# Loading the first operands in pieces, rounding W1 earlier, and moving one addition in a three-layer CIN kernel

## The edit

There are three edits. The first loads are cut smaller and reordered: the first two tiles of each half of W0 come ahead of the second piece of xr, the remaining five tiles behind it, and the last three tiles of xr come as two and one; VectorE folds the first two tiles of W0 as soon as they are there and makes the second group of products before it folds the rest. ScalarE rounds the first part of W1 before it waits for the first chunk's layer 0 and its relu, and the second part before it copies x3 for the second chunk (before, both came behind that copy). GpSimd's addition of the layer 0 and 1 outputs to their sum stands after step 4 of an iteration where it stood after step 1.

```diff
@@ sync @@
             load_x3(0)
             sp.dma_start(xr[:, 0:GROUP, :], xr_rows[0, :, 0:GROUP, :]).then_inc(xr_first, 16)
-            sp.dma_start(stage[:, 0:TILES[0], :], w0a).then_inc(w0_in, 16)
-            sp.dma_start(stage[:, TILES[0]:2 * TILES[0], :], w0b).then_inc(w0_in, 16)
+            sp.dma_start(stage[:, 0:GROUP, :], w0a[:, 0:GROUP, :]).then_inc(w0_first, 16)
+            sp.dma_start(stage[:, TILES[0]:TILES[0] + GROUP, :], w0b[:, 0:GROUP, :]).then_inc(w0_first, 16)
             sp.dma_start(xr[:, GROUP:wide, :], xr_rows[0, :, GROUP:wide, :]).then_inc(xr_in[0], 16)
-            load_shifted(0, 1)
+            sp.dma_start(stage[:, GROUP:TILES[0], :], w0a[:, GROUP:TILES[0], :]).then_inc(w0_in, 16)
+            sp.dma_start(stage[:, TILES[0] + GROUP:2 * TILES[0], :], w0b[:, GROUP:TILES[0], :]).then_inc(w0_in, 16)
+            sp.dma_start(xr[:, wide:wide + GROUP, :], xr_rows[0, :, wide:wide + GROUP, :]).then_inc(xr_third, 16)
+            sp.dma_start(xr[:, wide + GROUP:TILES[0], :], xr_rows[0, :, wide + GROUP:TILES[0], :]).then_inc(xr_in[1], 16)
@@ vector, make @@
+                elif layer == 0 and isinstance(i, int) and i < 0 and g == 2:
+                    dve.wait_ge(xr_third, 16)
@@ vector @@
-            make(-1, first, 1)
-            dve.wait_ge(w0_in, 32)
-            for t0, t1 in ((0, GROUP), (GROUP, TILES[0])):
+            def fold(t0, t1):
                 dve.tensor_tensor(stage[:, folded + t0:folded + t1, :], stage[:, t0:t1, :],
                                   stage[:, TILES[0] + t0:TILES[0] + t1, :], ALU.add).then_inc(w0_folded, 1)
-            for s in range(first + 1, first + 4):
-                make(-1, s, 1)
+
+            make(-1, first, 1)
+            dve.wait_ge(w0_first, 32)
+            fold(0, GROUP)
+            make(-1, first + 1, 1)
+            dve.wait_ge(w0_in, 32)
+            fold(GROUP, TILES[0])
+            make(-1, first + 2, 1)
+            make(-1, first + 3, 1)
@@ scalar @@
+            def round_first(k):
+                t0, t1 = W1_HALVES[k]
+                act.wait_ge(w1_in[k], 16)
+                round_weights(1, [g for g in ORDER if t0 <= GROUP * g < t1])
+
+            round_first(0)
             act.wait_ge(bias_in, 16)
             act.wait_ge(group_used, groups_over(-1, C_LAST))
...
+            round_first(1)
             copy_x3(-1, groups_over(-1, C_LAST))
-            for k, (t0, t1) in enumerate(W1_HALVES):
-                act.wait_ge(w1_in[k], 16)
-                round_weights(1, [g for g in ORDER if t0 <= GROUP * g < t1])
@@ gpsimd, iteration @@
-                    if s == 1 and not (number and i < 1):
+                    if s == 4 and not (number and i < 1):
                         add_first(i - 1)
```

More of the change, by code:

```diff
@@ L231, in cin_kernel @@
         xr_in = [sem(f"xr_in{g}") for g in range(2)]
-        xr_first = sem("xr_first")
+        xr_first, xr_third = sem("xr_first"), sem("xr_third")
+        w0_first = sem("w0_first")
         x3_in = sem("x3_in")
```

## The computation

```python
def _cin(x, Ws, bs):                     # x: 512 x 39 x 16, hidden 128, 128, 128
    F0 = x.shape[1]
    h = x
    outs = []
    n = len(Ws)
    for i, (W, b) in enumerate(zip(Ws, bs)):
        L = W.shape[-1]
        Fk = h.shape[1]
        Wr = W.reshape(F0, Fk, L)
        z = jnp.einsum('bfd,bgd->bfgd', x, h)
        cur = jax.nn.relu(jnp.einsum('bfgd,fgl->bld', z, Wr) + b[None, :, None])
        if i != n - 1:
            h = cur[:, :L // 2]
            direct = cur[:, L // 2:]
        else:
            direct = cur
        outs.append(direct)
    return jnp.concatenate(outs, axis=1).sum(-1)
```

## The kernel as it stood

| | before |
|---|---|
| time, median of 3 runs (lowest to highest) | 568.4 us (567.83 to 568.78) |
| the profiled execution: its time / its span | 569.13 us / 567.3 us |
| TensorE busy / granted clock | 559.6 us (99%) / 1.00 |
| VectorE, GpSimd, ScalarE busy | 534.4 (94%), 515.7 (91%), 389.5 us (69%) |
| TensorE's waits that the trace names: filler operand at the start, GpSimd's zl, the W0 fold | 1.3, 1.2, 1.2 us |

### Profiler output for the unedited kernel

The page is one execution under the profiler, slowest core; times in us unless marked ns, Lnnn a source line. Parts: engine busy times, 40 slices in busy tenths (PEclk is TensorE's granted clock), DMA queues, the critical chain, the costliest instruction groups (busy, mean ns, idle before and its releaser), DMA issues.

```text
span 567.3 us, 7654 instructions
## 1 busy us (share of the span) xinstructions
PE 559.6 (99%) x2013; PEld 374.8 (66%) x2013; DVE 534.4 (94%) x484; ACT 389.5 (69%) x517; POOL 515.7 (91%) x336
## 2 busy tenths in 40 slices
PE   8999999999999999999999999999999999999997
PEld 3445676767666676776766667676676766666665
DVE  4679999999999999999999999999999999999984
ACT  2354786967769676776967768586776967667562
POOL 2287999999999999999999999999999999999984
PEclk9999999999999999999999999999999999999999
DMA  8995991937739185581937639194672918540001
GB/s 316 425 412 219 422 420 60 348 143 248 270 99 355 64 316 202 195 317 70 325 128 281 236 134 341 50 339 172 226 290 81 362 76 285 215 149 0 1 2 37
DMA packets 21103, 122.41 MB, mean 216 GB/s; under 512 B 2400, under 2 KB 3552, under 8 KB 8928
## 3 DMA queue, kind: packets, MB, share of 16 engines
q1 hardware_dynamic: 21088, 122.24, 57.6%
HBM read 121.70 MB, written 0.52 MB: 215 GB/s over the span
## 4 chain that ended last, share of the span: by engine, by line
PE 85%; DMA 5%; POOL 3%; issue 3%; ACT 2%; DVE 1%; SPq 0%; POOLq 0%; ACTq 0%; DVEq 0%
PE acc L689 85%; DMA xr<-in_xr_rows 5%; POOL zl L589 2%; POOL wl L576 1%; DVE z L381 1%; ACT zh L468 1%; ACT h_in L478 0%; POOL sum L603 0%; DVE zv L381 0%; ACT direct L482 0%; DVE sum L440 0%; ACT x3p L496 0%; POOL wh L570 0%; PE acc L727 0%; SPq L312 0%
## 5 line engine op out<-in xcount | busy, mean ns | idle before, releaser
L589 POOL TENSOR_TENSOR zl<-z,zh 128x512 fp32r<-128x512 f32 (+1 forms) x273 | 461.4, 1726 | 21.7 <-ACT zh L468 21.5
L381 DVE TENSOR_TENSOR z<-xb,h_in 128x1024 f32<-128x1024 f32 x259 | 306.2, 1215 | 11.8 <-issue 5.5
L468 ACT ACTIVATE zh<-z 128x512 fp32r<-128x512 f32 (+1 forms) x273 | 216.5, 798 | 109.3 <-DVE z L381 93.6
L689 PE MATMUL acc<-zh,wh 128*128 128x512 f32 x546 | 283.2, 523 | 1.5 <-POOL zl L589 1.2
L689 PE MATMUL acc<-zl,wh 128*128 128x512 f32 x531 | 209.2, 394 | 0.0
L689 PE MATMUL acc<-zh,wl 128*128 128x512 f32 x500 | 196.9, 394 | 0.0
L689 PE MATMUL acc<-z,wn 128*128 128x512 f32 x334 | 170.3, 591 | 0.0
L689 PEld LDWEIGHTS acc<-zh,wh 128*128 128x128 f32 x546 | 102.6, 188 | 69.9 <-issue 39.8
L689 PEld LDWEIGHTS acc<-zh,wl 128*128 128x128 f32 x500 | 94.1, 188 | 53.7 <-issue 40.6
L689 PEld LDWEIGHTS acc<-zl,wh 128*128 128x128 f32 x531 | 99.6, 188 | 22.9
L468 ACT ACTIVATE zh<-zv 128x1024 fp32r<-128x1024 f32 (+1 forms) x91 | 87.2, 958 | 38.6 <-DVE zv L381 36.4
(11 more groups left out here) (36 smaller groups left out, 84.9 us busy)
## 6 DMA issues: line engine op xcount, KB each, us to landing
xb<-in_x_rows SPq DMA_DIRECT2D x80, 1024.0 KB, 6.3
xr<-in_xr_rows SPq DMA_DIRECT2D x15, 1024.0 KB, 5.4
xr<-in_xr_rows SPq DMA_DIRECT2D x16, 768.0 KB, 4.6
x<-in_x_rows SPq DMA_DIRECT2D x16, 256.0 KB, 3.2
xb<-in_w SPq DMA_DIRECT2D x2, 768.0 KB, 12.3
xr<-in_xr_rows SPq DMA_DIRECT2D x2, 512.0 KB, 5.4
xb<-in_w SPq DMA_DIRECT2D x2, 512.0 KB, 10.5
xb<-in_w0a SPq DMA_DIRECT2D x1, 448.0 KB, 5.3
```

Source lines behind the costliest of these rows:

```text
L381: dve.tensor_tensor(to, xs[0:rw, t0:t0 + n, :], h[layer][0:rw, :].unsqueeze(1).to_broadcast([rw, n, B]), ALU.mult).then_inc(z_made, 1)
L468: act.activation(zh[0:rw, zh_at(slot):zh_at(slot) + k, :], src, ACT.Copy).then_inc(zh_ready, 1)
L589: pool.tensor_tensor(zl[0:rw, slot, 0:p, :], z[0:rw, slot, 0:p, :], hi.bitcast(F32), ALU.subtract).then_inc(pool_split, 1)
L689: mm = pe.matmul(into[:], w, zz, start=first and k == order[0] and m == 0, stop=last and k == order[-1] and m == len(terms) - 1)
```

## Expected

The prediction took the load queue to bound the opening and TensorE the rest from 64.31 us. To 568.4 us it added 0.45 us for the addition and about 0.1 for the queue, less perhaps 0.1: 568.9 us, range 567.5 to 569.7.

## On the chip

Change in run time: +0.16%.

The changed kernel takes 569.24 us (median of 22 runs, 568.23 to 570.17) against 568.15 us before (22 runs). The ratio is 1.0016, with a 95% interval of 1.001 to 1.0022: about 0.9 us slower. The profiled executions differ by 0.5 us in their spans (567.8 against 567.3 us).

What follows compares the result with a forecast made beforehand.

Steps and rivals of the forecast that it cites:

- a time within 0.2% of the kernel before: Whole kernel: the middle of three forecast cases, neither faster nor slower by over 0.2%, given a chance of 0.69.
- The opening's gain would not reach the end: Opening: TensorE, arriving earlier, would wait for products of the second chunk's xr, still landing at about 30.9 us.
- layer 0 would end 0.5 to 1 us sooner: Opening: early first W0 tiles would remove most of TensorE's 1.17 us wait for the fold.
- The addition costs 1.28 - 0.83 = 0.45 us: First looped iteration: GpSimd's 1.28 us addition, less 0.83 us idle before 58.23 us, delays the subtraction ending at 64.26 us.
- Later iterations have TensorE as the limit and hide it: Loop after its first iteration: TensorE sets the time, so the moved addition adds no cost there.
- TensorE as the limit, and the opening as all that could change: From 64.31 us the chain of waits lies on TensorE alone for 424.94 us, so only the opening can change.
- less perhaps 0.1 somewhere at the end: End of the kernel: a possible gain of 0.1 us, subtracted in the forecast sum.
- The queue: about 0.1 us: Load queue in the opening: smaller pieces make it slower by an estimated 0 to 0.4 us, entered as about 0.1.
- The rounding holds nobody up: Rounding W1 earlier frees ScalarE and GpSimd where neither holds anybody up; no size given.

## Review

### Why the prediction was nearly right in time, and where its reasons were not

The main cause of the 0.9 us is GpSimd's addition, moved three steps on, which costs some 0.48 us by the traces; moved by itself it made the kernel slower by a ratio of 1.0013 (1.0004 to 1.0022). It costs in one place, the last chunk. There it lets GpSimd idle for 0.83 us and then takes 1.29 us in front of the subtractions of layer 1; TensorE waits for one of them, layer 1 ends late, and VectorE's idle time before the last layer grows: it is 2.66 to 2.69 us in the five profiles with the addition at its old place there, and 3.15 or 3.16 us in the three with it moved (eight kernels were profiled: before, after, and six with parts of the change). In a looped chunk VectorE still has products for layer 0 of the next chunk to make while layer 1's relu is done; in the last chunk there is no next one, and VectorE waits. With the addition moved in the last chunk alone the ratio was 1.0007 (0.9999 to 1.0016), and with it moved everywhere but there 0.9998 (0.9989 to 1.0006).

The same eight profiles show where time is won or lost at all. From VectorE's first product for the second chunk to its first product for the last chunk they take 474.9 to 475.2 us, whatever was changed. From there to the end they take 61.3 us with the addition at its old place in the last chunk, and 61.7 or 61.8 us with it moved. So a delay of the opening passes through to the end, a delay of GpSimd and TensorE by some 0.4 us in the loop does not, and the moved addition costs behind the start of the last chunk alone.

- **The time.** 568.9 us was forecast, 569.24 us came; a time within 0.2% of the kernel before was the likeliest case and came true. That the two times lie so close is in part luck: the forecast added 0.45 us to 568.4 us, a median of 3 runs, where 22 runs of the kernel before gave 568.15 us, and the measured change, about 0.9 us, is twice the forecast one.
- **The opening's gain would not reach the end.** Right. Layer 1 began 0.23 us earlier and TensorE gave it back in a 0.24 us wait at 39.45 us, since the second chunk's xr came no earlier. The forecast that layer 0 would end 0.5 to 1 us sooner was too high, it ended 0.24 us sooner: the wait for the whole fold was traded for one of 1.31 us for the second part of it.
- **The addition costs 1.28 - 0.83 = 0.45 us.** The number fits, the place was wrong, and with it a reason. The sum was made for the first looped iteration, where the addition fills 0.83 us of idle time at its new place. In the last chunk the idle times are others (0.83 us at the old place, where nothing fills it, and 0.21 us behind the new one), so that the cost there, 0.48 us, comes so near to 0.45 us is luck. The step that failed is "Later iterations have TensorE as the limit and hide it", by which the 0.45 us of the first looped iteration would stay to the end and the last chunk would cost nothing. TensorE does resume 0.47 us late at 64.78 us (0.36 us without the 0.11 us by which the second chunk's xr came later in that profile), but nothing follows from it: VectorE paces the loop and never saw it. Between 66 and 484 us its only waits are thirteen of some 0.4 us for ScalarE's rounding of its own product, and none for TensorE or GpSimd. Waits of VectorE (us in total, times, longest us), kernel before and then kernel after:

```profile
DVE zh L391 <- ACT zh L468: 5.5, 13, 0.4
```

```profile
DVE zh L397 <- ACT zh L479: 5.4, 13, 0.4
```

- VectorE's product of the fourth chunk's xr starts 0.11 us later than before, which is just the lateness of the load at 30.96 us, and not 0.47 us; its first product for the last chunk, at 506 us, starts 0.01 us later. That 0.1 us is gone by then says little: the stretch between varies by 0.3 us over the eight profiles. Timeline of VectorE, kernel before and then kernel after:

```profile
99.88 1.22 DVE L381 TENSOR_TENSOR zv<-xr,x3p 128x1024 f32<-128x1024 f32 x1
...
506.02 1.22 DVE L381 TENSOR_TENSOR zv<-xr,x3p 128x1024 f32<-128x1024 f32 x1
```

```profile
99.99 1.22 DVE L387 TENSOR_TENSOR zv<-xr,x3p 128x1024 f32<-128x1024 f32 x1
...
506.03 1.22 DVE L387 TENSOR_TENSOR zv<-xr,x3p 128x1024 f32<-128x1024 f32 x1
```

- The prediction read TensorE as the limit, and the opening as all that could change, from 424.94 us of chain on it without a pause. That row hides short waits, since a matmul's modelled end lies behind the start of the next. In the timeline of TensorE after the change, at the hand-over of a step:

```profile
97.97 0.40 PE L704 MATMUL acc<-zh,wl 128*128 128x512 f32 x1
98.20 0.40 PE L704 MATMUL acc<-zl,wh 128*128 128x512 f32 x1
98.60 0.50 PE L704 MATMUL acc<-zh,wh 128*128 128x512 f32 x1
```

- Two starts are normally 0.23 us apart; the last two are 0.40 us apart, a wait of some 0.17 us with no idle time in brackets. The windows view of the loop, before and then after, shows TensorE busy for all of 98 us in both:

```profile
66.00:164.00 98.00, 98.00 (x367) 68.15 (x366) 96.65 (x88) 73.17 (x95) 95.31 (x59) 1.00 0.62 236
```

```profile
66.50:164.50 98.00, 98.00 (x368) 68.52 (x367) 96.66 (x88) 73.40 (x95) 95.33 (x59) 1.00 0.61 234
```

- The Trainium skill says in "Perfetto Trace Analysis", section "Identifying the Most-Contended Engine", that matmul busy share is not a good measure of how close TensorE is to its roofline, and judges its headroom by the arithmetic done (MFU) and the busy share of the weight loads. The trace agrees: 98.00 of 98.00 us by matmuls, 68.15 us by weight loads, and VectorE at 96.65 us turned out to set the pace. How much room the 68.15 us stand for, no run here shows.
- **"less perhaps 0.1 somewhere at the end".** The wrong way round: the end is where the cost arose.
- **The queue: about 0.1 us.** The prediction gave no row for this term, and it was probably too small. With the loads cut alone the ratio was 1.0007 (0.9998 to 1.0016), with the loads cut and the rounding moved 1.0008 (0.9999 to 1.0017), so about 0.4 us each time, though neither interval excludes zero. The rates point the same way: from 5 to 10 us the three kernels with cut loads moved 358 to 368 GB/s, the five with whole loads 378 to 410. The means differ by 30 GB/s, 0.15 MB in 5 us, which is 0.36 us at the some 420 GB/s of the stretch behind 15 us, an estimate. The second chunk's xr was first used at 30.23 to 30.96 us with cut loads and at 29.31 to 30.85 us with whole ones, which overlap. That the cut loads cost this is likely, not shown. The Trainium skill, "DMA: Bandwidth & Descriptors", section "Bandwidth", gives lower rates for smaller transfers (341 GB/s at 1 MB, 138 GB/s at 64 KB) when GpSimd issues them. Here SyncE issues the loads, and the direction agrees with these rows.
- **The rounding holds nobody up.** Nothing speaks against it: alone it measured a ratio of 1.0000 (0.9991 to 1.0009), and neither layer 1's input nor the second chunk's x3 came later against the end of layer 0.

The addition's 0.48 us, read from the traces, and the 0.36 us estimated for the loads add to 0.84 us, against the 0.9 us measured; only the first is shown. The profiles before and after can't show the second: the spans differ by 0.5 us, nearly all of it behind 506 us, since in the profile before the second chunk's xr happened to come later than in any other kernel with whole loads.

### What to carry to other kernels

A cost on an engine near its limit is not the same in each pass of a pipelined loop: it is swallowed where another engine sets the pace and other work covers the wait, and shows in the last pass, where nothing follows; so price a moved instruction in the first, a middle and the last pass. Idle time left at the old place of an instruction is lost when it can't be used by what follows, whatever the new place. Before calling TensorE the limit, look at the distance between matmul starts and at whether VectorE's rows move when TensorE's do. Where the pace of a loop is fixed, as here, time the stretches ahead of it and behind it one by one: a difference of 0.5 us that the spread of the opening hides is plain in the stretch at the end.

### What the runs showed of the hardware that was not expected

A matmul row can show TensorE busy for 98.00 of 98.00 us in a stretch in which it waited 0.17 us at a hand-over. And the opening is where executions differ: the second chunk's xr was first used between 29.31 and 30.96 us in the eight profiles, 1.65 us apart, also among kernels whose loads were the same (29.31 to 30.85 us). The last chunk then began 474.9 to 475.2 us later in all eight, so the spread of the opening is still there in the spans.
